# First stage of a two-layer graph kernel: f and the own term kept apart, VectorE scales the vector columns, later loads behind the first chunk

## The chip, the cores and the metric

One core of a Trainium2 chip. Times are device microseconds (us) of the whole kernel, and a lower time is better. The kernel before was run three times, and once more under the hardware profiler.

## What is computed

Two message-passing layers over a graph of 12500 nodes with 160 features each (64 scalars and 32 vectors of 3 components) and 200000 edges, sorted by destination. In a layer every node's row is multiplied by small matrices in two versions: f, which is gathered by the edges, and the own term, which stays with the node. Cut to what matters, for the first layer:

```python
sc_s, sc_v = _fctp_scalar_attr(xs, xv, Wsc0, Wsc1, a)    # own term
f_s, f_v = _fctp_scalar_attr(xs, xv, Wl1_0, Wl1_1, a)    # f
h = gelu(gelu(edge_scalar_attr @ Wfc1 / 8**.5) @ Wfc2 / 8.0)
w = h @ Wfc3 / 8.0
gs, gv = f_s[edge_src], f_v[edge_src]
mid = products of w, gs, gv and edge_attr                # per edge
ns = segment_sum(mid, edge_dst)                          # per node
x = layernorm(x + own term + alpha * (ns @ Wl2))
```

`_fctp_scalar_attr` multiplies scalars by one matrix, each of the three vector components by another, and the result by the node's attribute a and a constant. The second layer has the same form with one hidden layer and no alpha.

## The kernel before

**The first stage** is what the change touches. The host lays a node's features out as 96 vector columns and 64 scalar ones (D = 160). Nodes lie in NT = 98 tiles of 128, in 14 chunks of CH = 7 tiles. `chunks` writes chunks 0, 1, 12 and 13 out and puts the ten between them into a hardware loop. Chunks alternate between two buffers (index b).

For each chunk SyncE's queue (`load0`, L467, L468, L473) loads `xT1` (448 KB, the last 128 features, transposed), `xT2` (128 KB, the first 32 features of four tiles under one another, a "quad") and the rows of x (560 KB) into `rows_in`, whose rows are 161 floats apart. It waits with the first two for the matmuls of two chunks before, and with the third for the base rows of then.

TensorE (`chunk0`) does per tile one matmul of `xT1` by 256 weight columns into `row_ps`, two PSUM banks used in turn, which counts on `psum`; it waits for ScalarE's count `made` of two tiles before. In front of tiles 0 and 4 of a chunk it does one matmul of a quad (256 or 192 columns: four or three tiles with 64 each, the vector component held in the first 32 features) into `quad_ps`, two other banks. All matmuls are 32-bit, and a trace shows two records for each. Before the first it waits for the constants and for VectorE's scaling of the weights.

ScalarE (`scaled_rows`) takes each tile out of PSUM with two operations: L757 the quad's 64 columns of this tile, L758 the 256 row columns, both times the node's attribute. They go to `two[:, b, j, :, :]`, where the rows of f (index 0) and of the own term (index 1) alternate tile by tile, 160 floats each. At the chunk's end ScalarE waits for its own count, issues the store of f to DRAM (L762, 560 KB, from runs of 160 floats), and goes on to the next chunk once the store of two chunks before has landed (`out0`, `out1`) and the base rows of then are done (`base`).

GpSimd (`base_rows`, L536) adds own term and x into `base`, 1120 columns a chunk.

VectorE scales the weights of both layers (L1293 to L1301), sets five tiles to a constant, and runs `look_at_dst`: a test of the destination indices in a chain of 15 counted steps on tiles of 1568 columns. TensorE sums its outcome in one tiny matmul behind all chunks, VectorE makes a flag of it (L1311), and every engine then takes the fast or the general branch of the edge stage. SyncE starts its edge loads behind the flag.

The loads at the start: SyncE's queue issues constants (195 KB) and the first layer's weights (737 KB, 1474 columns) ahead of chunk 0; ScalarE's issues attributes (49 KB), `dst_all` and `first_all` (784 KB each), `bases` (98.5 KB) and the second layer's weights (737 KB). SP and ACT issue on two DMA queues, q1 and q10, which share the core's 16 DMA engines.

**The edge stage** of a layer runs 196 groups of 8 tiles of 128 edges: GpSimd gathers rows of f (L490, 8 issues a group), TensorE makes the edge weights and sums the products by destination, VectorE makes the products, and ScalarE applies the activations and empties PSUM. GpSimd's first gather waits for all 14 stores of f, so the stage stands behind the first one. The change touches it only in where `two` keeps the second layer's f (`block_scaled`).

Of the kernel before, what the change touches and what calls it, by code (L numbers as in the profile page):

```python
# [27 lines left out]
ALU = mybir.AluOpType  # L28
# [3 lines left out]
P = 128  # L32
# [3 lines left out]
DX = D - P  # L36
# [189 lines left out]
def build(nc, dram):  # L226
# [17 lines left out]
    with ExitStack() as ctx:  # L244
# [52 lines left out]
        two = sb("two", [P, 2, CH, 2, D])  # L297
# [22 lines left out]
        def turned2(blk):  # L320
# [10 lines left out]
            "consts_in", "bases_in", "attr_in", "memsets", "weights_in0", "weights_in1", "weights_scaled", "dst_in",  # L331
# [3 lines left out]
            "in0", "in1", "turned_in0", "turned_in1", "psum", "made", "base", "out0", "out1")}  # L335
# [121 lines left out]
        def _(sp):  # L457
            sp.dma_start(consts[:, :], dram["consts"]).then_inc(s["consts_in"], 16)
            sp.dma_start(wt[0][:, :], dram["w0"]).then_inc(s["weights_in0"], 16)

            def load0(i, b):
# [11 lines left out]
                sp.dma_start(rows_in[:, b, :, 0:D], x_in[:, k, :]).then_inc(n0[f"in{b}"], 16)  # L473

            for c in range(4):
                load0(c - c % 2, c % 2)
            with sp.Fori(2, CHUNKS // 2) as j:
                for b in range(2):
                    load0(j * 2, b)
# [50 lines left out]
        def _(pool):  # L530

            def base_rows(i, b):
# [3 lines left out]
                nc.gpsimd.tensor_tensor(base[:, chunk_cols(i, b), :], two[:, b, :, 1, :], rows_in[:, b, :, 0:D],  # L536
                                        ALU.add).then_inc(n0["base"], 1)
# [69 lines left out]
        def block_scaled(act, blk, j):  # L607
            n, ps, out = nb[0], bank[blk.banks[1 + j]], two[:, 0, blk.slot]
# [134 lines left out]
        def scaled_rows(act):  # L743

            def body(i, b):
# [540 lines left out]
        def _(dve):  # L1286
            for L in layers:
# [9 lines left out]
                if L.n == 0:  # L1297
                    last.then_inc(s["weights_scaled"], 1)
# [102 lines left out]
```

## Time and profile before

| | us |
|---|---|
| three runs, median (lowest, highest) | 4191.01 (4185.79, 4197.40) |
| the profiled execution, its own time | 4187.39 |
| its span, first to last instruction | 4185.50 |
| TensorE matmul busy | 3984.1, 95% |
| VectorE busy | 2742.3, 66% |
| ScalarE busy | 1677.5, 40% |
| GpSimd busy | 3069.1, 73% |
| mean granted TensorE clock | 0.945 of full |

Busy times count the instructions of an engine, not its waits, branches or DMA issues. Several engines are busy at once, so the shares add up to more than one. The views that answer what sets the end are the chain that ended last (followed back from the last instruction through what released each step) and the timeline of a stretch.

### The profile page before, as it was taken

The page shows a single profiled execution, that of the slowest core. Times are in us where ns is not written, and L with a number is a line of the kernel's source. Part 1 is how long each engine was busy: PE and PEld are TensorE (multiplying, and loading weights), DVE is VectorE, ACT ScalarE, POOL GpSimd, SP SyncE. Part 2 cuts the span into 40 slices and gives each one's busy share as a digit, 9 for nine tenths or more (in the row PEclk, how much of TensorE's full clock was granted, in tenths as well). Part 3 has the DMA queues.
Part 4 walks back from the last instruction along what each step waited for, and adds up shares of the span by engine and source line. Part 5 has one row for each costly group of instructions (what it writes and reads, how often), then busy time and mean ns, then how long its engine had stood idle before and what let it go on. Part 6 is the DMA issues. An engine that isn't in the chain of part 4 may idle for free.

```text
span 4185.5 us, 87280 instructions
## 1 busy us (share of the span) xinstructions
PE 3984.1 (95%) x21614; PEld 2963.5 (71%) x21614; DVE 2742.3 (66%) x9405; ACT 1677.5 (40%) x4599; POOL 3069.1 (73%) x3154
## 2 busy tenths in 40 slices
PE   7899999999999999999979998999999999999997
PEld 4677777777777777777756776777776677777766
DVE  2576767677676767767646666666666666666665
ACT  6244444444444444444423333333333333333333
POOL 2777777777777777777747777777777777777774
PEclk9899999999999999999979899989899988998998
DMA  8533333333333333333323333333333333333333
GB/s 260 155 92 93 88 94 89 91 90 91 93 87 93 90 90 89 91 93 88 92 61 88 89 91 88 92 91 87 92 88 91 90 91 90 87 91 88 92 88 69
DMA packets 409765, 396.94 MB, mean 95 GB/s; under 512 B 187184, under 2 KB 346032, under 8 KB 409712
## 3 DMA queue, kind: packets, MB, share of 16 engines
q0 software_dynamic: 150528, 257.10, 26.6%
q1 hardware_dynamic: 231584, 112.64, 10.8%
q10 hardware_dynamic: 27600, 26.60, 1.9%
q8 instruction: 20, 0.33, 0.0%
q14 instruction: 33, 0.27, 0.0%
HBM read 331.60 MB, written 64.43 MB: 95 GB/s over the span
## 4 chain that ended last, share of the span: by engine, by line
PE 52%; POOL 29%; issue 12%; DMA 3%; DVE 1%; ACT 1%; POOLq 0%; ACTq 0%; SPq 0%; DVEq 0%
PE bank L780 52%; POOL gath L490 29%; DMA gath<-f,ints 2%; DMA ysb<-in_y 1%; DVE prod L1003 0%; ACT two L758 0%; DMA f<-two 0%; PE bank L802 0%; PE bank L803 0%; DVE prod L1000 0%; DVE prod L1006 0%; DMA xT<-in_xT 0%; DVE stats L1041 0%; ACT two L757 0%; SPq L366 0%
## 5 line engine op out<-in xcount | busy, mean ns | idle before, releaser
L490 POOL DMA_INDIRECT gath<-f,ints x3136 | 3036.0, 968 | 1004.3 <-issue 972.0
L780 PEld LDWEIGHTS bank<-sel,prod 128*128 128x128 f32 x12544 | 1716.7, 200 | 645.0 <-DVE prod L1006 196.9
L780 PE MATMUL bank<-sel,prod 128*128 128x64 f32 x12544 | 1662.8, 278 | 133.9 <-DVE prod L1006 113.6
L780 PE MATMUL bank<-weights,h 128*128 128x384 f32 x3136 | 1414.2, 534 | 0.0
L1000 DVE TENSOR_TENSOR prod<-bank,gath 128x256 f32<-128x256 f32 x1568 | 663.9, 423 | 825.0 <-PE bank L780 791.9
L780 PEld LDWEIGHTS bank<-weights,h 128*128 128x128 f32 x3136 | 519.7, 198 | 362.7 <-issue 245.3
L987 DVE TENSOR_TENSOR gy<-gath,ysb 128x768 f32<-128x768 f32 x392 | 375.8, 959 | 413.3 <-DMA gath<-f,ints 412.5
L662 ACT ACTIVATE zsum<-bank 128x161 f32<-128x161 f32 x392 | 120.0, 306 | 1128.3 <-PE bank L780 1111.0
L1003 DVE TENSOR_TENSOR prod<-bank,gath 128x192 f32<-128x192 f32 x1568 | 545.1, 348 | 0.0
L574 ACT ACTIVATE h<-bank 128x512 f32<-128x512 f32 x588 | 351.2, 597 | 434.1 <-PE bank L780 425.5
L780 PE MATMUL bank<-ea,weights 32*128 32x512 f32 x784 | 453.1, 658 | 8.3 <-DMA ea<-in_ea 4.9
L567 ACT ACTIVATE zA<-bank 64x128 f32<-64x128 f32 x1568 | 427.6, 273 | 23.4
L559 ACT ACTIVATE zB<-bank 96x128 f32<-96x128 f32 (+1 forms) x784 | 211.7, 270 | 403.6 <-PE bank L780 393.4
L1006 DVE TENSOR_TENSOR prod<-bank,dots 128x64 f32<-128x64 f32 x1568 | 336.6, 215 | 0.0
L655 ACT ACTIVATE zrow<-bank 128x161 f32<-128x161 f32 x392 | 119.9, 306 | 410.8 <-PE bank L780 409.7
L1121 DVE TENSOR_TENSOR sel<-sel,ysb 128x512 f32<-128x512 f32 x392 | 267.7, 683 | 0.0
L780 PEld LDWEIGHTS bank<-weights,zA 128*128 128x128 f32 x1568 | 235.4, 206 | 0.0
L780 PE MATMUL bank<-weights,zA 128*128 128x97 f32 (+1 forms) x1568 | 232.8, 274 | 0.0
L780 PE MATMUL bank<-weights,zB 128*128 128x161 f32 x784 | 212.7, 355 | 3.7 <-ACT zA L567 3.6
L780 PE MATMUL bank<-h,weights 128*128 128x512 f32 x392 | 213.5, 627 | 0.7 <-ACT h L574 0.7
L780 PE MATMUL bank<-zrow,place 128*128 128x161 f32 x784 | 197.0, 334 | 0.4 <-ACT zrow L655 0.4
L995 DVE TENSOR_TENSOR dots<-dots,gy 128x256 f32<-128x256 f32 x392 | 167.3, 427 | 13.4
(76 smaller groups left out, 2534.0 us busy)
## 6 DMA issues: line engine op xcount, KB each, us to landing
gath<-f,ints POOLq DMA_INDIRECT x3136
acc<-zsum SPq DMA_DIRECT2D x392, 80.5 KB
rows_in<-acc SPq DMA_DIRECT2D x98, 161.0 KB, 2.9
ea<-in_ea SPq DMA_DIRECT2D x196, 64.0 KB
rows_in<-in_x SPq DMA_DIRECT2D x14, 560.0 KB, 4.6
f<-two ACTq DMA_DIRECT2D x14, 560.0 KB, 5.1
base<-base SPq DMA_DIRECT2D x14, 560.0 KB
xT<-base SPq DMA_DIRECT2D x49, 160.0 KB, 3.0
```

The costliest lines, as they stand in the source:

```text
L490: nc.gpsimd.indirect_dma_start(g_out, None, f_dram[l][:, :], bass.IndirectOffsetOnAxis(ap=idx, axis=0)).then_inc(done, 16)
L559: last = nc.scalar.activation(by_tile(cols, zB[rows, :]), cols(aggB_ps[rows, :], c), ACT.Copy)
L567: last = nc.scalar.activation(by_tile(cols, out), cols(bank_a[rows, :], c), ACT.Copy)
L574: return nc.scalar.activation(out, ps[:, :], L.func, scale=fan_in ** -0.5)
L662: nc.scalar.activation(zsum[:, g.b, :], z_ps[:, 0:ZW], ACT.Copy).then_inc(e["zsum"], 1)
L780: return nc.tensor.matmul(out, lhsT, rhs, start=start, stop=stop)
L987: return nc.vector.tensor_tensor(gy[:, :, :].rearrange("p t (c u) -> p t c u", c=3), rows[:, :, 0:DV].rearrange("p t (c u) -> p t c u", c= ...
L995: return nc.vector.tensor_tensor(out, out, gy[:, :, 2 * MV:DV], ALU.add)
L1000: nc.vector.tensor_tensor(out[:, :, 0:P].rearrange("p h (k u) -> p h k u", k=2), w3[:, :, 0:P].rearrange("p h (k u) -> p h k u", k=2), row ...
L1003: nc.vector.tensor_tensor(out[:, :, P:P + DV].rearrange("p h (c u) -> p h c u", c=3), w3[:, :, P:P + MV].unsqueeze(2).to_broadcast([P, 2, ...
L1006: return nc.vector.tensor_tensor(out[:, :, P + DV:PN], w3[:, :, P + MV:WN], dot, ALU.mult)
L1121: step(nc.vector.tensor_tensor(sel[:, d, :, 0:NB - 1, :], sel[:, d, :, NB - 1, :].unsqueeze(2).to_broadcast([P, TILES, NB - 1, SLOTS]), ys ...
```

## The change

- `two` becomes `[P, 2, 2, CH, D]`: for a buffer, all seven rows of f and then all seven of the own term. The store of f, `two[:, b, 0]`, and GpSimd's input are one run of 1120 floats per partition.
- The rows of x go to `xn`, whose rows lie without gaps, instead of `rows_in`.
- ScalarE keeps L758 alone. VectorE scales the vector columns: one operation for the quad of tiles 0 to 3 (256 columns) and one for tiles 4 to 6 (192), counted on the new semaphore `quads`. The store, the base rows and TensorE's reuse of a quad bank wait for `quads`.
- VectorE's program is written out by hand: `scaled_quads(dve, c)` for chunk c stands between the weight scaling, the memsets and the steps of the test. It waits for the same `out` and `base` counts as ScalarE.
- SyncE's queue starts with the node part of the first weights (512 columns), then chunks 0 and 1, then constants and the rest of the weights, on a semaphore of their own. TensorE's wait for the constants moves behind its chunks.
- ScalarE's loads of `dst_all`, `first_all`, `bases` and the second weights are issued behind the store of chunk 1.

The diff, without the declarations of semaphores and without the scaling code, which is moved into the two functions named here as it was:

```diff
-        two = sb("two", [P, 2, CH, 2, D])
+        two = sb("two", [P, 2, 2, CH, D])
...
-            sp.dma_start(consts[:, :], dram["consts"]).then_inc(s["consts_in"], 16)
-            sp.dma_start(wt[0][:, :], dram["w0"]).then_inc(s["weights_in0"], 16)
+            sp.dma_start(wt[0][:, 0:W_H1], dram["w0"][:, 0:W_H1]).then_inc(s["weights_in0"], 16)
 
             def load0(i, b):
...
-                sp.dma_start(rows_in[:, b, :, 0:D], x_in[:, k, :]).then_inc(n0[f"in{b}"], 16)
+                sp.dma_start(xn[:, b], x_in[:, k, :]).then_inc(n0[f"in{b}"], 16)
 
             for c in range(4):
                 load0(c - c % 2, c % 2)
+                if c == 1:
+                    sp.dma_start(consts[:, :], dram["consts"]).then_inc(s["consts_in"], 16)
+                    sp.dma_start(wt[0][:, W_H1:W_END], dram["w0"][:, W_H1:W_END]).then_inc(s["edge_weights_in0"], 16)
...
                 pool.wait_ge(n0["made"], i * CH + (b + 1) * CH)
-                nc.gpsimd.tensor_tensor(base[:, chunk_cols(i, b), :], two[:, b, :, 1, :], rows_in[:, b, :, 0:D],
-                                        ALU.add).then_inc(n0["base"], 1)
+                pool.wait_ge(n0["quads"], i * QUADS + (b + 1) * QUADS)
+                nc.gpsimd.tensor_tensor(base[:, chunk_cols(i, b), :], two[:, b, 1], xn[:, b], ALU.add).then_inc(n0["base"], 1)
...
                 for j in range(CH):
                     tile = b * CH + j
                     act.wait_ge(n0["psum"], i * CH + (tile + 1))
-                    attribute = attr[:, bass.ds((i + b) * CH + j, 1)]
-                    of_vx = quad_ps[j // QUAD][:, j % QUAD * 2 * DX:(j % QUAD + 1) * 2 * DX]
-                    nc.scalar.activation(two[:, b, j, :, 0:DX], of_vx.rearrange("p (a n) -> p a n", a=2), ACT.Copy, scale=attribute)
-                    nc.scalar.activation(two[:, b, j, :, DX:D], row_ps[tile % 2][:, 0:2 * P].rearrange("p (a n) -> p a n", a=2),
-                                         ACT.Copy, scale=attribute).then_inc(n0["made"], 1)
+                    nc.scalar.activation(two[:, b, :, j, DX:D], row_ps[tile % 2][:, 0:2 * P].rearrange("p (a n) -> p a n", a=2),
+                                         ACT.Copy, scale=attr[:, bass.ds((i + b) * CH + j, 1)]).then_inc(n0["made"], 1)
                 act.wait_ge(n0["made"], i * CH + (b + 1) * CH)
                 act.sem_inc(s["tick"], 1)
-                act.dma_start(f0_v[:, chunk_cols(i, b), :], two[:, b, :, 0, :]).then_inc(n0[f"out{b}"], 16)
+                act.wait_ge(n0["quads"], i * QUADS + (b + 1) * QUADS)
+                act.sem_inc(s["tick"], 1)
+                act.dma_start(f0_v[:, chunk_cols(i, b), :], two[:, b, 0]).then_inc(n0[f"out{b}"], 16)
+                if isinstance(i, int) and i == 0 and b == 1:
+                    act.dma_start(dst_all, dram["dst_all"]).then_inc(s["dst_in"], 16)
+                    act.dma_start(first_all, dram["first_all"]).then_inc(s["dst_in"], 16)
+                    act.dma_start(bases[:, :], dram["bases"]).then_inc(s["bases_in"], 16)
+                    act.dma_start(wt[1][:, :], dram["w1"]).then_inc(s["weights_in1"], 16)
...
         def _(act):
             act.dma_start(attr[:, :], dram["attr"]).then_inc(s["attr_in"], 16)
-            act.dma_start(dst_all, dram["dst_all"]).then_inc(s["dst_in"], 16)
-            act.dma_start(first_all, dram["first_all"]).then_inc(s["dst_in"], 16)
-            act.dma_start(bases[:, :], dram["bases"]).then_inc(s["bases_in"], 16)
-            act.dma_start(wt[1][:, :], dram["w1"]).then_inc(s["weights_in1"], 16)
             act.wait_ge(s["attr_in"], 16)
             scaled_rows(act)
...
-            pe.wait_ge(s["consts_in"], 16)
             pe.wait_ge(s["weights_scaled"], 1)
...
                         if reused(i) or b > 0:
-                            pe.wait_ge(n0["made"], i * CH + (b * CH - CH + min(CH, (q + 1) * QUAD)))
+                            pe.wait_ge(n0["quads"], i * QUADS + (b * QUADS - QUADS + q + 1))
                         mm(quad_ps[q][:, 0:cols], xT2[:, b, q, :], wt[0][:, W_N2:W_N2 + cols])
...
+            pe.wait_ge(s["consts_in"], 16)
             pe.wait_ge(s["span_step"], SPAN_STEPS)
             mm(z_ps[0:1, 0:1], worst[:, 14:15], ones[:, 0:1]).then_inc(s["span_sum"], 1)
...
+        def scale_node_weights(L):
...
+        def scale_edge_weights(L):
...
+        def scaled_quads(dve, c):
+
+            b = c % 2
+            if c >= 2:
+
+                dve.wait_ge(n0[f"out{b}"], c // 2 * 16)
+                dve.wait_ge(n0["base"], c - 1)
+            for q in range(QUADS):
+                lo, n = q * QUAD, min(QUAD, CH - q * QUAD)
+                dve.wait_ge(n0["psum"], c * CH + lo + 1)
+                attributes = attr[:, c * CH + lo:c * CH + lo + n].unsqueeze(1).unsqueeze(3).to_broadcast([P, 2, n, DX])
+                nc.vector.tensor_tensor(two[:, b, :, lo:lo + n, 0:DX],
+                                        quad_ps[q][:, 0:n * 2 * DX].rearrange("p (t a n) -> p a t n", t=n, a=2),
+                                        attributes, ALU.mult).then_inc(n0["quads"], 1)
+
+        @block.vector
+        def _(dve):
+            dve.wait_ge(s["weights_in0"], 16)
+            scale_node_weights(layers[0]).then_inc(s["weights_scaled"], 1)
+            dve.wait_ge(s["attr_in"], 16)
+            scaled_quads(dve, 0)
+            scaled_quads(dve, 1)
+            dve.wait_ge(s["edge_weights_in0"], 16)
+            scale_edge_weights(layers[0])
+            nc.vector.memset(zeros[:, :], 0.0)
+            nc.vector.memset(ones[:, :], 1.0)
+            nc.vector.memset(tT2[:, :, :], 0.0)
+            scaled_quads(dve, 2)
+            nc.vector.memset(carry[:, :, :], 0.0)
+            nc.vector.memset(ea[:, :, :], 0.0).then_inc(s["memsets"], 1)
+            scaled_quads(dve, 3)
...
             dve.wait_ge(s["dst_in"], 32)
             dve.wait_ge(s["bases_in"], 16)
+            dve.wait_ge(s["consts_in"], 16)
 
             link(nc.vector.tensor_tensor(span, dst_all, first_all, ALU.subtract))
+            scaled_quads(dve, 4)
             extreme(0, span, ALU.max)
             link(extreme(1, span, ALU.min))
+            scaled_quads(dve, 5)
 
             link(nc.vector.tensor_tensor(per_group(span), per_group(dst_all), of_groups(1), ALU.subtract))
+            scaled_quads(dve, 6)
...
             link(extreme(2, span, ALU.max))
...
+            scaled_quads(dve, 7)
             link(nc.vector.tensor_tensor(per_group(span), per_group(dst_all), of_groups(0), ALU.subtract))
+            scaled_quads(dve, 8)
...
+            scaled_quads(dve, 9)
...
+            scaled_quads(dve, 10)
...
-            look_at_dst(dve)
+            scaled_quads(dve, 11)
+            dve.wait_ge(s["weights_in1"], 16)
+            scale_node_weights(layers[1])
+            scale_edge_weights(layers[1]).then_inc(s["weights_scaled"], 1)
+            scaled_quads(dve, 12)
+            scaled_quads(dve, 13)
```

## Rows read from the trace of the kernel before

**Rows 1.** The page, the chain that ended last, share of the span by engine
```profile
PE 52%; POOL 29%; issue 12%; DMA 3%; DVE 1%; ACT 1%; POOLq 0%; ACTq 0%; SPq 0%; DVEq 0%
```

**Rows 2.** The chain in order of time, first stage: start us, us, what
```profile
2.12 9.54 DMA xT<-in_xT
...
104.06 3.52 DMA f<-two
```

**Rows 3.** Timeline, one chunk of the loop: start us, us, engine line op [idle before]
```profile
55.21 2.83 PE L780 MATMUL bank<-weights,xT 128*128 128x256 f32 x10 [1.33 <-ACT two L758]
...
56.03 0.31 ACT L757 ACTIVATE two<-bank,attr 128x64 f32<-128x64 f32 x1 [0.31 <-PE bank L780]
56.24 0.47 ACT L758 ACTIVATE two<-bank,attr 128x256 f32<-128x256 f32 x1
...
56.76 0.30 PEld L780 LDWEIGHTS bank<-weights,xT 128*128 128x128 f32 x2 [0.26 <-ACT two L758]
...
57.80 0.47 ACT L758 ACTIVATE two<-bank,attr 128x256 f32<-128x256 f32 x1
...
59.36 0.47 ACT L758 ACTIVATE two<-bank,attr 128x256 f32<-128x256 f32 x1
...
60.05 0.38 ACTq L762 DMA_DIRECT2D f<-two  x1
60.77 0.31 ACT L757 ACTIVATE two<-bank,attr 128x64 f32<-128x64 f32 x1 [0.94 <-PE bank L780]
```

**Rows 4.** Timeline of ScalarE, the stores of chunk 1 and chunk 11
```profile
27.41 0.40 ACTq L762 DMA_DIRECT2D f<-two  x1
...
92.37 0.38 ACTq L762 DMA_DIRECT2D f<-two  x1
```

**Rows 5.** DMA queues and landing times, 40 to 92 us
```profile
q1 hardware_dynamic: 9472, 9.23, 64.4%
q10 hardware_dynamic: 7296, 4.59, 27.7%
...
f<-two ACTq DMA_DIRECT2D x8, 560.0 KB, 5.1
```

**Rows 6.** DMA, 98 to 108 us, in 40 slices: busy tenths, GB/s
```profile
DMA  9843399999999200000000000000899999999354
GB/s 346 261 131 100 118 289 289 271 282 276 271 284 266 82 0 0 0 0 0 0 0 0 0 0 0 0 0 8 246 282 266 271 279 259 279 271 236 70 86 28
```

**Rows 7.** Two stretches of the start: busy of each engine, clock, DMA share, GB/s
```profile
2.00:5.00 3.00, 0.00 (x0) 0.00 (x0) 0.00 (x0) 0.00 (x0) 0.00 (x0) 1.00 0.97 330
8.00:9.00 1.00, 0.00 (x0) 0.00 (x0) 0.99 (x8) 0.00 (x0) 0.00 (x0) 1.00 1.03 430
```

**Rows 8.** Timeline, the start
```profile
1.66 0.45 ACTq L769 DMA_DIRECT2D resid<-in_first_all  x1
...
3.08 3.50 SPq L467 DMA_DIRECT2D xT<-in_xT  x1
...
13.92 1.28 ACT L757 ACT_TABLE_LOAD   x1 [13.92 <-PE bank L780]
```

**Rows 9.** DMA issues, 0 to 20 us: KB, us to landing
```profile
consts<-in_consts SPq DMA_DIRECT2D x1, 195.0 KB, 2.8
```

**Rows 10.** Timeline of VectorE, its test of dst
```profile
18.87 1.79 DVE L1255 TENSOR_TENSOR gath<-gath,resid 128x1568 f32<-128x1568 int32 x1
20.70 3.48 DVE L1251 TENSOR_REDUCE worst<-gath 128x1 f32<-128x1568 f32 x2
...
27.85 3.64 DVE L1262 TENSOR_TENSOR gath<-gath,bases 128x1568 f32<-128x1568 int32 x1
...
37.65 0.16 DVE L1282 TENSOR_TENSOR worst<-worst 128x1 f32<-128x1 f32 x1
```

**Rows 11.** Timeline of GpSimd, the base rows
```profile
27.45 2.39 POOL L536 TENSOR_TENSOR base<-two,rows_in 128x1120 f32<-128x1120 f32 x1 [3.32 <-ACT two L758]
```

**Rows 12.** The page, VectorE's product out of PSUM
```profile
L1000 DVE TENSOR_TENSOR prod<-bank,gath 128x256 f32<-128x256 f32 x1568 | 663.9, 423 | 825.0 <-PE bank L780 791.9
```

More of the change, by code:

```diff
@@ L330, in build @@
         s = {n: sem(n) for n in (
-            "consts_in", "bases_in", "attr_in", "memsets", "weights_in0", "weights_in1", "weights_scaled", "dst_in",
+            "consts_in", "bases_in", "attr_in", "memsets", "weights_in0", "edge_weights_in0", "weights_in1", "weights_scaled", "dst_in",
             "span_step", "span_sum", "flag_set", "tick")}
         n0 = {n: sem(f"n0_{n}") for n in (
-            "in0", "in1", "turned_in0", "turned_in1", "psum", "made", "base", "out0", "out1")}
+            "in0", "in1", "turned_in0", "turned_in1", "psum", "made", "quads", "base", "out0", "out1")}
         nb = [{n: sem(f"b{l}_{n}") for n in (
@@ L607, in block_scaled @@
         def block_scaled(act, blk, j):
-            n, ps, out = nb[0], bank[blk.banks[1 + j]], two[:, 0, blk.slot]
+            n, ps, out = nb[0], bank[blk.banks[1 + j]], two[:, 0, 0, PAIR * blk.slot:PAIR * blk.slot + PAIR]
             if j == 0 and blk.reused():
@@ L1233, in edge_dve_general @@
             all_blocks(dve, one)
-        def look_at_dst(dve):
+        def scale_node_weights(L):
+            w, own_s, own_v = wt[L.n], MS ** -0.5, MV ** -0.5
+            for f, c in ((1.0, 0), (L.own_scale, 1)):
+                a = W_N1 + c * P
+                nc.vector.tensor_scalar(w[:, a:a + 2 * MV], w[:, a:a + 2 * MV], own_v * f, None, ALU.mult)
+                nc.vector.tensor_scalar(w[:, a + 2 * MV:a + P], w[:, a + 2 * MV:a + P], own_s * f, None, ALU.mult)
+                of_vx = w[:, W_N2:W_H1].rearrange("p (q a n) -> p q a n", q=QUAD, a=2)[:, :, c, :]
+                last = nc.vector.tensor_scalar(of_vx, of_vx, own_v * f, None, ALU.mult)
+            return last
@@ new lines, in scale_edge_weights @@
+        def scale_edge_weights(L):
+            w = wt[L.n]
+            nc.vector.tensor_scalar(w[:, W_ZA1:W_ZB], w[:, W_ZA1:W_ZB], L.scale, None, ALU.mult)
+            nc.vector.tensor_scalar(w[0:DV, W_ZB:W_END], w[0:DV, W_ZB:W_END], L.scale, None, ALU.mult)
+            return nc.vector.tensor_scalar(w[DV:P, W_ZB:W_END], w[DV:P, W_ZB:W_END], L.scale * 3 ** -0.5, None, ALU.mult)
+        def scaled_quads(dve, c):
[10 more added lines that the diff above has]
+                                        attributes, ALU.mult).then_inc(n0["quads"], 1)
@@ L1283, in look_at_dst @@
             assert count[0] == SPAN_STEPS
-        @block.vector
-        def _(dve):
-            for L in layers:
-                dve.wait_ge(s[f"weights_in{L.n}"], 16)
-                w, own_s, own_v = wt[L.n], MS ** -0.5, MV ** -0.5
-                for f, c in ((1.0, 0), (L.own_scale, 1)):
-                    a = W_N1 + c * P
-                    nc.vector.tensor_scalar(w[:, a:a + 2 * MV], w[:, a:a + 2 * MV], own_v * f, None, ALU.mult)
-                    nc.vector.tensor_scalar(w[:, a + 2 * MV:a + P], w[:, a + 2 * MV:a + P], own_s * f, None, ALU.mult)
-                    of_vx = w[:, W_N2:W_H1].rearrange("p (q a n) -> p q a n", q=QUAD, a=2)[:, :, c, :]
-                    last = nc.vector.tensor_scalar(of_vx, of_vx, own_v * f, None, ALU.mult)
-                if L.n == 0:
-                    last.then_inc(s["weights_scaled"], 1)
-                nc.vector.tensor_scalar(w[:, W_ZA1:W_ZB], w[:, W_ZA1:W_ZB], L.scale, None, ALU.mult)
-                nc.vector.tensor_scalar(w[0:DV, W_ZB:W_END], w[0:DV, W_ZB:W_END], L.scale, None, ALU.mult)
-                last = nc.vector.tensor_scalar(w[DV:P, W_ZB:W_END], w[DV:P, W_ZB:W_END], L.scale * 3 ** -0.5, None, ALU.mult)
-            last.then_inc(s["weights_scaled"], 1)
-            nc.vector.memset(zeros[:, :], 0.0)
-            nc.vector.memset(ones[:, :], 1.0)
-            nc.vector.memset(tT2[:, :, :], 0.0)
-            nc.vector.memset(carry[:, :, :], 0.0)
-            nc.vector.memset(ea[:, :, :], 0.0).then_inc(s["memsets"], 1)
-            dve.wait_ge(s["consts_in"], 16)
-            look_at_dst(dve)
+            scaled_quads(dve, 11)
[4 more added lines that the diff above has]
+            scaled_quads(dve, 13)
             dve.wait_ge(s["span_sum"], 1)
```

## The prediction

> **What bounds it.** I read the chain that ended last first, because only work on it can move the end. Matmuls and the gathers' issue hold 81% of the span, and ScalarE's work on `two`, of which the first stage consists, about 1% [rows 1]. So this is an edit of the first stage alone, about 107.6 us up to the landing of the last store of f (104.06 + 3.52) [rows 2]. The edge stage begins behind it, since its gathers read f; what the first stage loses or gains shifts everything later by the same amount. One per cent is 42 us, and a measurement of this kernel can tell about 0.3%, 12.6 us, from no change; the whole question is whether the first stage becomes that much shorter.
>
> Next I read the chain in order of time for how the stage begins. The first matmul waits for its xT, 9.54 us in flight from its issue at 2.12 [rows 2]. Then I read the timeline of one chunk of the loop. TensorE and ScalarE hand each other two PSUM banks: the matmul of row tile 2 starts at 55.21, ScalarE scales its vector columns at 56.03 and its other columns at 56.24 for 0.47, and 0.05 later the matmul of row tile 4 may start, 56.76. Two tiles take 57.80 - 56.24 = 1.56 us: 0.82 from matmul to ScalarE, 0.21 for L757, 0.47 for L758, 0.05 back. At the chunk's end ScalarE finishes at 59.36 + 0.47 = 59.83, starts the store's issue at 60.05 and is back at work at 60.77 [rows 3]. From the store of chunk 1 to that of chunk 11, ten chunks, it is 92.37 - 27.41 = 64.96 us [rows 4], 6.50 each, and ScalarE's own sequence, not its busy share, makes them.
>
> Last I read the DMA, the rival bound. Over 40 to 92 us the two queues hold the engines 64.4 + 27.7 = 92.1% of the time; q10, with nothing but stores of f in it, moved 4.59 MB in 7296 packets, 629 bytes each, that is, one row of 160 floats at a time. A store lands a median 5.1 us after issue [rows 5], against the 6.5 us or so in which its buffer is wanted again. So DMA is near its limit, but no chunk in the loop waits for it in the chain.
>
> **The parts.** Sizes are against the profiled execution, 4187.39 us (span 4185.50).
>
> (a) The start. Before, the first xT stands behind consts (195 KB) and all weights (737 KB) on its queue, and beside 2452 KB on ScalarE's. After, there are 49 KB of attributes, 256 of the 737 KB of weights (512 of 1474 columns) and 576 KB of xT: 0.90 MB. The engines moved about 330 GB/s, 0.99 MB, between 2 and 5 us [rows 7], so this is through at 4.8; consts, the first load, landed 2.8 after an issue at 0.74 though its bytes are a small part of that [rows 9], and I allow 1.3 for landing: 6.1 instead of 11.8. The weights come first on the queue, so VectorE's six short scalings of them are done by then. consts and the other weights now follow chunk 1's x, and nothing on the path wants them. Gain **5.7**, bounds 4 (landing as slow as 7.8) and 7. The table load, 1.28, stays on the path [rows 8].
>
> (b) The cycle. L757 goes from ScalarE to VectorE. The pair of tiles then costs 0.82 + 0.47 + 0.05 = 1.34, say 1.35. Three such cycles lie in a chunk of 7 tiles: 3 x 0.21 = 0.63. At the boundary ScalarE starts with the row operation at once: 0.21 more. It has one more wait and one more count to step over; the 0.22 from 59.83 to 60.05 holds one such pair and the 0.34 behind the issue two waits with their count [rows 3], so 0.10. Net 0.74 a chunk, and 13 chunks (1 to 13) give **9.6**; chunk 0, where a slower TensorE covers part, **0.3**. A chunk of the loop goes from 6.50 to 5.76. Bounds for the 9.6: 5 (DMA, below) and 11 (the extra wait costs nothing). TensorE has room: 10 matmul records in 2.83 us, waits included [rows 3], which puts the 18 of a chunk under 5.1.
>
> (c) VectorE's new work costs two operations a chunk, 256 and 192 columns out of PSUM by an attribute. The nearest row is its product out of PSUM, 128x256 in 0.42 us [rows 12], so under 0.8 a chunk and 11 in all. It is hidden: TensorE asks for a quad bank only a chunk later, and the store and the base rows want both quads at the chunk's end, over 1 us after the second is written. The cover is thin in one place, because the test of dst, the memsets and the scaling of the second layer's weights now lie between these operations in VectorE's queue. The longest piece between two uses is two reductions, 3.48 us [rows 10]. The free part of a chunk on VectorE is 5.76 - 0.8 = 5.0, so it fits: **0**, bounds 0 and -2.
>
> While GpSimd's base rows ran at 27.45 for 2.39, VectorE's subtraction of two SBUF tiles, started at 27.85, took 3.64 instead of 1.79, and ended when GpSimd had been done for about as long as it takes alone [rows 10, 11]. So two-tile operations wait for the base rows. The new quad operation reads one input from PSUM, and no row shows such a one beside GpSimd. I bound it by both: 0, or a wait up to 2.3. Either is covered, because the first quad is ready as the base rows start, and TensorE wants its bank some 4 us later. The Trainium skill, "SBUF — State Buffer", section "SBUF: two separate sides", says that the pair of ports is an exclusive lock, taken by VectorE against a reading GpSimd only with two SBUF inputs; by that it would be 0.
>
> (d) ScalarE's four loads. They were issued at the start, in the shadow of (a); now they stand in ScalarE's queue between the store of chunk 1 and the work of chunk 2, where the path runs. One issue takes 0.45 and the next follows at once [rows 8]: 4 x 0.46 = **-1.85**. Should the queue refuse issues as SP's did at 3.08 (3.50 us), it would be 3.5 more; that one stood behind a load in pieces of one row, which the change makes seven times as long, so I don't take it.
>
> (e) What those loads do to the stores. Queue 10 then holds 560 KB of f and 2404 KB of loads, and the store of chunk 2 lines up behind them. Let S be the issue of store 1. Chunk 4 wants its buffer, freed by store 2, at S + 1.85 + 2 x 5.76 + 0.5 = S + 13.9. Until store 2 has landed the engines must move 3.03 MB, 0.57 MB of store 2, and some 2.6 MB of what SP loads meanwhile for chunks 3 to 5: 6.2 MB. At 430 GB/s, the rate of long loads [rows 7], that is 14.4, and 2.0 for start and landing: S + 16.4, a stall of **-2.5**. Bounds: 0 (most of the loads through before SP's next ones start) and -9.5 (289 GB/s: 9.23 + 4.59 MB in 52 us at 92.1% busy [rows 5]).
>
> (f) The tail. The last store goes out alone. It ran at 271 to 289 GB/s with the engines fully busy [rows 6], 2.0 of its 3.52 us; at 400 it is 1.4. **+0.5**, bounds 0 and 0.8.
>
> Sum: 5.7 + 9.6 + 0.3 - 1.85 - 2.5 + 0.5 = **11.8 us** saved. The profiled execution lies 3.6 below the median of the three runs (4191.01) and in their spread (4185.79 to 4197.40). From the one I get 4175.6, from the other 4179.2; I say **4178**.
>
> **Rivals.**
>
> *The DMA keeps its rate.* Long runs bring nothing, and 0.921 x 6.50 = 5.99 us of DMA a chunk becomes the floor [rows 5]. For: the engines are busy at 92% and the reads share them. Against: the same engines moved 430 GB/s in long packets [rows 7] and 280 in 640-byte ones [rows 6]. Then the cycle gives 13 x 0.51 = 6.6 instead of 9.6, the backlog in (e) costs about 5 and the tail nothing: 5.7 + 6.6 + 0.3 - 1.85 - 5 = 5.8 saved, 4183. The Trainium skill, "DMA: Bandwidth & Descriptors", section "Specifications", puts the smallest transfer for line rate at 512 bytes or more; by that rule the 640-byte rows are at line rate already and this rival holds. The row of the lone store speaks against it.
>
> *No backlog.* The four loads go through while SP pauses: 11.8 + 2.5 = 14.3 saved, and up to 16 with a start at its better bound: 4174.
>
> *VectorE's queue sets the chunk.* It executes in order. If a piece of the test stands before a quad whose store ScalarE has reached, ScalarE waits at the chunk's end with the next chunk behind it. Its price is at most the whole test, from 18.87 to 37.81, 18.9 us [rows 10], and some five waits of 2.4 behind the base rows, 12: 31, against 11.8 saved, 19 slower, 4208. It decides once a piece with its wait exceeds the free 5.0. A subtraction behind the base rows, 1.8 + 2.4 = 4.2, does not; two reductions would, 3.5 + 2.4, if they waited for GpSimd too. That is why I give it little.
>
> *It doesn't do what it says*: the runs could still be cut at 640 bytes. That is the first rival's time.
>
> **The numbers.** Forecast as in the sum 0.70, its own range 8 to 15 saved (4174 to 4181); DMA keeps its rate 0.15; no backlog 0.10; VectorE 0.05. Over 12.6 us saved: four in ten of the first and the third whole, with the noise of two medians: 0.40. Slower by over 0.3%: 0.04, most of the VectorE case. Within 0.3%: 0.56. The range reaches from 4170 (17 to 19 saved, the good bounds of (a) and (e)) to 4188 (2 saved, the bad ones or the first rival on a high run).
>
> **What would show it.** First matmul near 6.1 us; ScalarE's row operations 1.35 apart for two tiles in the loop; stores of f some 5.8 apart; four issues of 0.46 behind the second store, and behind them one wait of 2 to 3 us for `f<-two` before chunk 4; q10 in packets of 4480 bytes and a DMA share near 75% with over 280 GB/s; VectorE's quad operations of 0.42 and 0.35; the last store landing in about 3.0; the first gather near 97.5 instead of 109.48. It is wrong if the chunks stay over 6 us with the DMA share over 0.9, if ScalarE's wait ahead of a store is for VectorE, or if the edge stage behind does not keep its length.

## The result, and the profile after

The changed kernel takes a median of 4179.9 us in 20 runs (4173.12 to 4193.72), the one before 4188.68 (4182.64 to 4200.70). The medians are 8.8 us apart. The ratio is 0.9983, 95% interval 0.9975 to 0.9991, which is 7.1 us less, or 3.8 to 10.5 by the interval: within 0.3%, as was held likeliest. The forecast of 4178 stood on 11.8 us of saving, more than the interval allows; the first stage gave 7.9. That 4178 and 4179.9 lie so close is in part luck, as the part on the sum below says.

The page after, its span and the chain that ended last, by engine:

```profile
span 4183.2 us, 87271 instructions
...
PE 48%; POOL 31%; issue 14%; DMA 4%; DVE 2%; ACT 1%; POOLq 0%; SPq 0%; ACTq 0%; DVEq 0%
```

As in [rows 1], nothing here tells of the stage. The place where the stage hands over does: the first gather on GpSimd, at 109.48 before. The timeline of GpSimd after, with the base rows of one chunk and that gather:

```profile
50.25 2.55 POOL L539 TENSOR_TENSOR base<-two,xn 128x1120 f32 x1 [5.29 <-ACT two L756]
...
101.61 1.09 POOL L492 DMA_INDIRECT gath<-f,ints  x1 [2.23 <-issue]
```

The first gather comes 7.87 us earlier, and the 7.1 us by the ratio agree. One profiled execution isn't a measure of the total: its span is only 2.3 shorter than before, within the spread of runs. For the same reason the prediction's sign that the edge stage keeps its length can't be read here: from the first gather to the end it is 4185.5 - 109.48 = 4076.0 before and 4183.2 - 101.61 = 4081.6 after, and the 20 runs of either kernel spread over 18 us or more. So below the stage is read from the first gather, and the time from the ratios.

The chain in order of time, first stage (start us, us, what), answers to [rows 2]:

```profile
1.65 4.43 DMA xT<-in_xT
...
18.94 0.34 ACTq L762
19.31 0.46 ACTq L764
19.79 1.38 ACTq L765
21.20 0.78 ACTq L766
22.01 0.99 ACTq L767
23.52 0.48 ACT two L756
...
36.23 6.70 DMA xT<-in_xT
...
79.45 6.83 DMA xT<-in_xT
...
96.89 2.83 DMA f<-two
```

The first xT lands at 6.08. Behind store 1 (18.94) stand four issues on ScalarE's queue that last 0.46, 1.38, 0.78 and 0.99, and ScalarE takes up chunk 2 only at 23.52. Then two transposed loads of 6.7 and 6.8 us are on the path, ahead of chunks 5 and 12. No store is waited for until the last one, 2.83.

The timeline of ScalarE, chunk 2 and one steady chunk, answers to [rows 3]:

```profile
23.52 0.84 ACT L756 ACTIVATE two<-bank,attr 128x256 f32<-128x256 f32 x2 [4.76 <-issue]
...
30.46 0.37 ACTq L762 DMA_DIRECT2D f<-two  x1
...
57.10 0.84 ACT L756 ACTIVATE two<-bank,attr 128x256 f32<-128x256 f32 x2 [1.13 <-DVE two L1263]
58.46 0.91 ACT L756 ACTIVATE two<-bank,attr 128x256 f32<-128x256 f32 x2 [0.52 <-PE bank L781]
59.82 0.91 ACT L756 ACTIVATE two<-bank,attr 128x256 f32<-128x256 f32 x2 [0.45 <-PE bank L781]
61.18 0.47 ACT L756 ACTIVATE two<-bank,attr 128x256 f32<-128x256 f32 x1 [0.46 <-PE bank L781]
62.03 0.34 ACTq L762 DMA_DIRECT2D f<-two  x1
63.10 0.84 ACT L756 ACTIVATE two<-bank,attr 128x256 f32<-128x256 f32 x2 [1.44 <-DVE two L1263]
```

Two row operations start 58.46 to 59.82, 1.36 apart (1.56 before). In steady chunks the stores are 5.69 and 5.97 apart in turn, 5.83 on average, against 6.50. The rows at 57.10 and 63.10 name VectorE, because ScalarE's wait for `quads` stands last at a chunk's end. But VectorE's operation had ended at 54.41 (it is shown under (c) below), so it held nothing up: the 1.13 and 1.44 are ScalarE's own way over the waits and the store's issue, 0.94 in [rows 3].

Chunk 2 takes 30.46 - 23.52 = 6.94 from its first operation to its store, a steady chunk 62.03 - 57.10 = 4.93. Three stretches of the changed kernel (busy of PE, PEld, DVE, ACT and POOL, then granted clock, DMA share, GB/s) show what differs:

```profile
20.00:24.00 4.00, 0.00 (x0) 0.00 (x0) 0.00 (x0) 0.48 (x2) 1.43 (x1) 0.90 0.84 250
24.00:30.00 6.00, 5.96 (x14) 4.63 (x15) 1.92 (x3) 2.65 (x6) 0.00 (x0) 0.50 1.02 421
...
44.00:45.00 1.00, 1.00 (x4) 0.55 (x2) 0.35 (x1) 0.33 (x1) 0.96 (x1) 0.50 0.95 319
```

TensorE did nothing from 20 to 24 us, its granted clock went to 0.90 in that stretch and was 0.50 from 24 to 30, 1.2 GHz of 2.4, the lower of its two levels. Before, the stage ran at 1.00. The same came back at chunk 5: TensorE had waited 1.51 us for xT and started at 43.05, and the granted clock was 0.50 from 44 to 47. So a late xT cost a slower TensorE behind it too.

| store of chunk | before | after | gained so far |
|---|---|---|---|
| 0 | 21.76 | 14.09 | 7.67 |
| 1 | 27.41 | 18.94 | 8.47 |
| 2 | 33.92 | 30.46 | 3.46 |
| 4 | 47.03 | 42.53 | 4.50 |
| 5 | 53.35 | 50.36 | 2.99 |
| 11 | 92.37 | 85.34 | 7.03 |
| 12 | 98.24 | 91.93 | 6.31 |
| 13 | 104.06 | 96.89 | 7.17 |

The table is the result in short. Chunks 4 and 6 to 11 give 0.63 to 0.72 each, chunk 1 gives 0.80, chunk 3 0.38 and chunk 13 0.86. Three (2, 5 and 12) give nothing and take 5.0, 1.5 and 0.7 back. Most of what the start wins is lost at chunk 2.

### The profile page after: what moved, and what is told of

It reads as the page before. It is cut to its first block, busy times and chain, and to the rows that moved or that the text cites. A ratio compares the mean times of both kernels' runs of the same rounds, so it can differ in the third digit from the quotient of the medians.

```text
span 4183.2 us, 87271 instructions
## 1 busy us (share of the span) xinstructions
PE 3987.2 (95%) x21614; PEld 2969.8 (71%) x21614; DVE 2751.3 (66%) x9433; ACT 1659.9 (40%) x4501; POOL 3077.3 (74%) x3154
## 4 chain that ended last, share of the span: by engine, by line
PE 48%; POOL 31%; issue 14%; DMA 4%; DVE 2%; ACT 1%; POOLq 0%; SPq 0%; ACTq 0%; DVEq 0%
PE bank L781 47%; POOL gath L492 31%; DMA gath<-f,ints 2%; DMA ysb<-in_y 1%; DVE prod L1004 0%; DMA xT<-in_xT 0%; ACT two L756 0%; DVE prod L1007 0%; DVE stats L1042 0%; PE bank L803 0%; DVE prod L1001 0%; PE bank L804 0%; SPq L366 0%; POOLq L130 0%; DVE dots L993 0%
```

## The experiments

Unless said otherwise an edit is made in the changed kernel. All compute the full result, but the one with idle matmuls adds work that nobody reads. Ratios are against the kernel before. A first gather is from one execution. Up to the end of chunk 1, e11 is the changed kernel to the letter, and yet its store 1 comes at 19.93 against 18.94; so two first gathers that differ by 1 us or less are not told apart here.

| experiment | first gather, us | ratio, 95% interval |
|---|---|---|
| changed kernel | 101.61 | 0.9983 (0.9975 to 0.9991) |
| e1 loads at the start | 102.90 | 0.9981 (0.9972 to 0.9991) |
| e2 loads on SyncE's queue | 98.49 | 0.9975 (0.9965 to 0.9985) |
| e3 short runs | 101.12 | 0.9983 (0.9974 to 0.9993) |
| e4 quads on ScalarE | 106.30 | 1.0005 (0.9995 to 1.0015) |
| e5 small xT load first | 103.78 | 0.9984 (0.9970 to 0.9997) |
| e6 only x in short runs | 101.77 | 0.9978 (0.9967 to 0.9989) |
| e7 loads spread on SyncE's | 101.91 | 0.9972 (0.9960 to 0.9984) |
| e8 the same, short runs | 96.88 | 0.9978 (0.9967 to 0.9988) |
| e9 loads on GpSimd's, short runs | 97.94 | 0.9974 (0.9964 to 0.9984) |
| e10 the same, long runs | 100.00 | 0.9982 (0.9970 to 0.9994) |
| e11 idle matmuls in the pause | 105.98 | none, one execution |
| e12 only the quads moved | 101.52 | 0.9987 (0.9977 to 0.9997) |

**Which part wins: e12 and e4.** e12 keeps of the change only VectorE's quads and the order of VectorE's program (and TensorE's wait for the constants behind its chunks).

```diff
+            sp.dma_start(consts[:, :], dram["consts"]).then_inc(s["consts_in"], 16)
+            sp.dma_start(wt[0][:, :], dram["w0"]).then_inc(s["weights_in0"], 16)
...
-        two = sb("two", [P, 2, 2, CH, D])
+        two = sb("two", [P, 2, CH, 2, D])
```

> Of the change only the move of the vector columns to VectorE, with the order of VectorE's program that goes with it: loads in the order of before, all at the start, 640-byte pieces. Theory (this part is worth 0.6 to 0.7 a chunk, and the moved loads give back behind store 1 what they win at the start): first matmul near 11.8, stores 5.87 apart in the loop, no wait for xT, first gather at 100.5 to 102, which is where the changed kernel with all its parts stands (101.61); time 0.9975 to 0.9985 of before. Rival (the order of the loads is what wins): first gather at 104 to 107.

Its waits in the chain:

```profile
2.11 9.38 DMA xT<-in_xT
...
84.89 6.62 DMA f<-two
...
96.10 3.53 DMA f<-two
```

From store 1 to store 11 it is 58.91 us, 5.89 a chunk, and the first gather stands at 101.52, where the whole change stands: this part alone is worth 8.0 us of stage. The time, 0.9987, is a little above the 0.9975 to 0.9985 expected. VectorE's queue is on this kernel's path once, between stores 2 and 3: the memset of `ea`, 0.99 us, stands ahead of chunk 3's first quad operation. The two stores are 6.01 apart all the same. e4 undoes the part and keeps the rest.

```diff
+                    nc.scalar.activation(two[:, b, :, j, 0:DX], of_vx.rearrange("p (a n) -> p a n", a=2), ACT.Copy, ...)
```

> The changed kernel with ScalarE scaling the vector columns again, one operation per tile, and no quad operations on VectorE; layout and order of loads as changed. Theory (the chunk is ScalarE's sequence, 0.21 per two tiles and 0.21 at the boundary, less 0.1 for a wait): chunks in the loop 6.5 us apart instead of 5.83, first gather 8 to 9 us later than 101.61, near 110, which is where the kernel before stands (109.48). Rival (the DMA's rate was the bound and long runs lifted it): chunks under 6.2 apart, first gather before 106.

Steady chunks are 6.27 to 6.73 apart (one is 6.87), 6.48 on average without that one, as in the kernel before, so the cycle is ScalarE's sequence and not the DMA's rate. The first gather, at 106.30, is 4.7 later than with the quads on VectorE, not the 8 to 9 I expected. The chunks at which the changed kernel loses show why: chunk 5 takes 6.27 here against 7.83 there, chunk 2 11.07 against 11.52. A slower ScalarE covers part of the late xT, so the costs don't simply add up. The time is 1.0005 (0.9995 to 1.0015), though a first gather 3.2 us earlier than before would make 0.9992. That lies outside the interval, and no run shows where the rest went.

**What long runs bring: e3, e6, e5.** e3 sets both layouts back.

```diff
-        two = sb("two", [P, 2, 2, CH, D])
+        two = sb("two", [P, 2, CH, 2, D])
...
-                sp.dma_start(xn[:, b], x_in[:, k, :]).then_inc(n0[f"in{b}"], 16)
+                sp.dma_start(rows_in[:, b, :, 0:D], x_in[:, k, :]).then_inc(n0[f"in{b}"], 16)
```

> The changed kernel with f and own term alternating tile by tile again and x in the rows of 161, so 640-byte pieces for x and f; all else as changed. Theory (long runs raise the DMA rate): packets on q10 640 bytes again, a DMA share over 0.95 in 50 to 80 us against about 0.89, chunks 5.9 to 6.1 instead of 5.83 us apart, the last store lands in 3.5 instead of 2.8: first gather 2 to 4 us later than 101.61. Rival (ScalarE's sequence sets the chunk alone and the runs bring nothing): 5.83 apart as before and first gather within 1 us of 102.3.

DMA queues from 50 to 80 us, packets, MB and share of 16 engines, first of e3 and then of the changed kernel (compare [rows 5]):

```profile
q1 hardware_dynamic: 6024, 5.90, 71.8%
q10 hardware_dynamic: 4560, 2.87, 30.1%
```

```profile
q1 hardware_dynamic: 2162, 5.82, 66.1%
q10 hardware_dynamic: 720, 2.87, 23.2%
```

For nearly the same bytes q10's packets are 0.6 KB against 4 KB on average, and the share is 102% against 89%. So long runs do free the engines. They free no time: chunks are 5.87 apart against 5.83, and the first gather is 101.12 without them, no later than with them. In e3 no xT lands late in the loop, which pays for a last store that is 0.70 slower and for a late one ahead of chunk 13. In e6 only x is short, and the store long: one late xT, 6.74, ahead of chunk 12.

> The changed kernel with x read into the rows of 161 again (640-byte pieces), the store of f left in long runs. Theory (the long pieces of the store crowd the small xT load): landings of 6 us and more for xT stay, one to three waits of TensorE, first gather within 1.5 us of 101.61. Rival (the long x load, which sits in the same queue as xT, causes them): no landing over 5 us after the start, chunks at 5.83 throughout, as with both short, first gather near 99.

Over all kernels: the chains of the five with short stores (before, e3, e8, e9, e12) hold no xT past 30 us, and those of all nine with long stores hold one to three of 6.3 us or more, against a usual 3.6. It goes with the store's layout: e6 has one with x short. (No kernel had x long and the store short.) The same shows off the chain, too: from 30 to 90 us the small load, issued second, lands a median 5.0 us after its issue in the changed kernel, 4.0 in e6 and 3.6 in e3. e5 tests how.

```diff
-                sp.dma_start(xT1[:, b], ...)
                 sp.dma_start(xT2[:, b], ...)
+                sp.dma_start(xT1[:, b], ...)
```

> The changed kernel with one swap: of a chunk's two transposed loads, the small one (128 KB, 1024-byte pieces) is issued ahead of the large one (448 KB, 3584-byte pieces). Theory (the small load, issued last, meets the store of f, whose pieces are now 4480 bytes, and each of its pieces waits for one of those, so that it lands in 6.7 to 7 us in some chunks, which is what TensorE waited for in chunks 5 and 12): the 128 KB load lands within 3.6 us throughout, no wait of TensorE for xT above 0.5 us after the first, chunk 5 and chunk 12 take 5.8 and 5.0 instead of 7.8 and 6.6, first gather near 98.5. Rival (the late landing is of whichever transposed load comes last, or of a DMA engine that lags for another cause): the same number of landings over 6 us, now of the 448 KB load, and first gather at 101 to 103.

Issues of xT in e5 from 10 to 96 us: KB each, median us to landing.

```profile
xT<-in_xT SPq DMA_DIRECT2D x12, 448.0 KB, 5.8
xT<-in_xT SPq DMA_DIRECT2D x12, 128.0 KB, 3.4
```

The small load now lands in 3.4 and the large one in 5.8, and the late landings stay (6.50, 6.74 and 6.31 in the chain). My theory, that small pieces wait for long ones in turn, falls; the rival, that the load issued last is late, holds. A long store makes the second of the two loads late; by what means stays open.

**Where the four loads belong: e1, e2, e7, e8, e9, e10.** e1 issues them at the start again.

> The changed kernel with ScalarE's four loads issued at the start again, behind the attributes; all else as changed. Theory: their place behind store 1 cost 3.6 us of issue on ScalarE's queue, about 1.5 us more because TensorE's granted clock fell in the pause, and some 2 us of late xT for chunk 5. So without them behind store 1, chunk 2 takes about 5.8 instead of 11.5 us (store 1 to store 2), no clock below 1.00 in 20 to 30 us; but the first matmul waits beside 2.4 MB of other loads, near 9 to 10 us instead of 6.2. First gather near 98, 3 us earlier than 101.61. Rival (the pause was the DMA's backlog and comes with these bytes wherever they stand): first gather at 101 to 103.

Store 1 to store 2 is 5.77 and the clock stays at 1.00 from 20 to 30 us: the loss at chunk 2 is theirs. But the first matmul comes at 9.22, chunks 3 and 10 wait for late xT and take 8.47 and 8.60, and the first gather is 1.3 later, in the rival's range. e2 puts them on SyncE's queue behind the weights, e7 one after another behind chunks 1, 2 and 3.

```diff
+                    sp.dma_start(dst_all, dram["dst_all"]).then_inc(s["dst_in"], 16)
+                elif c == 2:
+                    sp.dma_start(first_all, dram["first_all"]).then_inc(s["dst_in"], 16)
+                elif c == 3:
...
```

> The changed kernel with the same four loads on SyncE's queue, behind the constants and the rest of the weights, ahead of chunk 2's xT; all else as changed. Theory (what hurt is that ScalarE issued them on the path): the first matmul stays near 6.2 us, the second store near 18.9, chunk 2 takes 5.8 to 7, the DMA hole at 10 to 14 us is filled; first gather near 96 to 97, 5 us earlier than 101.61. Rival (backlog): chunk 2's xT queues behind 2.4 MB and lands near 19 instead of 17, chunk 2 starts 2 us late, and first gather is near 99.

> The changed kernel with the four loads on SyncE's queue one after another behind chunks 1, 2 and 3 (dst, first, then bases and the second weights). Theory (cost of their place is ScalarE's issue, 3.6 us, the fallen clock, 1.6, and not their bytes): store 1 to store 2 takes 5.8 to 6.3 instead of 11.5, granted clock 1.00 in 20 to 30 us, no wait over 1 us for xT in chunks 2 to 4, first gather at 96 to 97. Rival (their 2.4 MB cost time wherever they lie, by delaying xT or a store): 3 to 5 us of waits between stores 1 and 5, first gather at 99 to 101.

The chain of e2 holds this in front of chunk 2:

```profile
13.00 8.22 DMA xT<-in_xT
```

ScalarE's issues are gone, and now chunk 2's xT stands behind 2.4 MB in the same queue: 10.54 between stores 1 and 2. In e7 the same happens one chunk later, 11.11 between stores 2 and 3. Both forecasts failed toward the rival (e7, at 101.91, went past its 101): a later place in the queue of xT moves the wait and doesn't remove it.

e8 is e7 with short runs, e9 has the loads on GpSimd's own queue, which nothing else uses in this stage, and e10 is e9 with long runs.

```diff
+            pool.wait_ge(n0["turned_in0"], 32)
+            pool.dma_start(dst_all, dram["dst_all"]).then_inc(s["dst_in"], 16)
+            pool.dma_start(first_all, dram["first_all"]).then_inc(s["dst_in"], 16)
...
```

> The same spread loads with f and own term alternating and x in rows of 161 again, 640-byte pieces. Theory (long runs leave the DMA idle at times but cost late xT landings, short ones keep it at full share without any): steady chunks 5.87 apart, no wait for xT after the first, one wait for a store near the end as in the kernel before, last store 0.7 later to land; first gather at 95.5 to 97, no later than with long runs. Rival (with 2.4 MB more to move the short pieces run out of rate): stores 2 to 5 over 6.3 apart, first gather 2 to 4 us later than with long runs.

> ScalarE's four loads on GpSimd's own DMA queue, issued once chunk 0's xT has landed; 640-byte pieces for f and x again; all else as changed. Theory (the loads cost time where another transfer stands behind them in a queue, a store on ScalarE's or xT on SyncE's, and where ScalarE spends its time on issuing them; short pieces give no late xT): nothing stands behind them, the DMA hole at 10 to 14 us takes them; first matmul near 5.5, store 1 near 18.5, store 1 to store 2 in 5.8 to 6.3, steady 5.87, one late store near the end as before (1.3); first gather at 93 to 94.5, time 0.9955 to 0.9970 of before. Rival (the bytes cost time on any queue, by the engines' rate): 3 us or more of waits between stores 1 and 4, first gather at 96.5 to 98.

> The same with the changed kernel's long runs for f and x. Theory (long pieces of the store bring late xT landings, near 6.7 us, in one to three chunks, 2 to 3 us of wait each): store 1 to 2 as with short pieces, then one to three chunks of 7.5 to 8.7 instead of 5.83, last store lands in 2.8 instead of 3.5; first gather at 94 to 98, later than with short pieces by 0.5 to 4. Rival (those late landings came from the backlog of the four loads): none, first gather 1 us earlier than with short pieces.

DMA steps in the chains past 14 us, short of the last store, of e8, e9 and e10:

```profile
18.21 9.31 DMA f<-two
...
79.66 7.24 DMA f<-two
```

```profile
15.04 5.82 DMA xT<-in_xT
...
80.74 7.26 DMA f<-two
```

```profile
20.27 7.18 DMA xT<-in_xT
...
52.35 6.69 DMA xT<-in_xT
...
77.90 6.81 DMA xT<-in_xT
```

From store 1 to store 4 it is 17.9 us in e12, which has these loads at the start and no late xT. The others take 19.9 (e9), 20.5 (e10), 20.8 (e8), 22.9 (e7), 22.2 (e2) and 23.6 (the changed kernel), and e3, the changed kernel with short runs, 23.4. Compared at one length of run, a queue of their own saves 3.5 us (e3 to e9) and 3.1 (the changed kernel to e10) of what their place behind store 1 costs. With short runs 2.0 remain against e12. The rival puts them down to the bytes. That is likely and not shown: e9 also has the constants and most of the first weights behind chunk 1, and its granted clock was 0.66 from 20 to 24 us, where e12 had 1.00.

Of the three forecasts of a first gather, e8's (95.5 to 97) came true with 96.88. e9's (93 to 94.5) missed, and 97.94 lies in the rival's range, though not with the 3 us of waits that the rival asked for. e10's (94 to 98) missed with 100.00; its late xT landings came as forecast. Long runs cost 2.06 in e10 against e9 and 5.0 in e7 against e8. e8 and e9 shorten the stage by 4.7 and 3.7 us beyond the changed kernel; their ratios, 0.9978 and 0.9974, don't separate from 0.9983.

**What the clock costs: e11.**

```diff
+            for _ in range(9):
+                mm(z_ps[:, 0:2 * P], wt[0][:, W_N1:W_N1 + P], wt[0][:, W_N1:W_N2])
```

> The changed kernel with nine matmuls of weights by weights into an unused bank between TensorE's chunks 1 and 2; their result is read by nobody. They run while ScalarE issues its four loads. Theory (1.6 of the 5.7 us that chunk 2 takes too long are a TensorE at half its granted clock after it had been idle 4.5 us): granted clock 1.00 in 20 to 30 us instead of 0.66; from ScalarE's first operation of chunk 2 to store 2 it takes 5.2 to 5.5 us instead of 6.94; the four issues still take 3.6. Rival (chunk 2 is slow because the DMA delays its data, or because the loads contend with TensorE): still 6.5 to 7 us there.

The same two stretches as above, now of e11, and ScalarE's chunk 2:

```profile
20.00:24.00 4.00, 4.00 (x20) 3.54 (x19) 0.00 (x0) 0.00 (x0) 2.43 (x1) 1.00 0.93 248
24.00:30.00 6.00, 4.94 (x20) 3.00 (x19) 3.12 (x5) 3.13 (x7) 1.02 (x1) 1.00 1.02 422
```

```profile
24.17 0.84 ACT L756 ACTIVATE two<-bank,attr 128x256 f32<-128x256 f32 x2 [4.43 <-PE bank L781]
...
29.07 0.37 ACTq L762 DMA_DIRECT2D f<-two  x1
```

The clock stays at 1.00, and the chunk takes 29.07 - 24.17 = 4.90, as a steady one does, instead of 6.94: the slow clock cost 2.0 there. The stage won nothing by it. Chunk 4's xT was now issued earlier and landed no earlier, and TensorE waited for it:

```profile
28.89 7.85 DMA xT<-in_xT
...
36.86 2.05 PE L781 MATMUL bank<-weights,xT 128*128 128x256 f32 x6 [2.80 <-DMA xT<-in_xT]
```

In the changed kernel that load was issued at 30.27 and landed after 6.0, at 36.3; here it landed at 36.74. Behind the wait of 2.80 us the granted clock was 0.50 from 38 to 44, so that the lower clock came after all, two chunks later. Stores 3 and 4 are 10.76 apart, and the stage was the longest of all experiments but e4.

## The prediction against it, point by point

(a) **The start, 5.7**: 11.79 to 6.21 is 5.6. Right; the other kernels with this start have their first matmul at 5.26 to 5.96 (7.37 with the small xT first, 9.22 with the four loads beside it).

(b) **The cycle, 9.6 and 0.3**: 1.36 for the pair against 1.35, 0.67 a chunk against 0.74, because the chunk's end costs slightly more. The step holds. Chunk 0 gained 7.67 - 5.6 = 2.1, not 0.3, and that is chance. In e11, which has the same program up to there, it gained 0.3: store 0 is at 15.08, 9.65 behind the first matmul, against 7.88 in the changed kernel and 9.97 before. The same 18 matmul records, of the changed kernel and of e11:

```profile
10.17 4.52 PE L781 MATMUL bank<-weights,xT 128*128 128x256 f32 x18 [1.05 <-ACT two L756]
```

```profile
9.39 6.29 PE L781 MATMUL bank<-weights,xT 128*128 128x256 f32 x18 [1.05 <-ACT two L756]
```

They take 4.52 us in the changed kernel, e2, e5, e7 and e8, and 6.1 to 6.7 in e1, e3, e6, e9, e10 and e11. The granted clock reads 1.00 in both groups, so why TensorE was slower stays open.

(c) **VectorE, 0**: right. The timeline of VectorE after, chunk 0's first operation and a later chunk's two:

```profile
8.37 0.42 DVE L1263 TENSOR_TENSOR two<-bank,attr 128x256 f32<-128x256 f32 x1 [3.99 <-PE bank L781]
...
50.50 0.42 DVE L1263 TENSOR_TENSOR two<-bank,attr 128x256 f32<-128x256 f32 x1 [0.40 <-PE bank L781]
54.05 0.36 DVE L1263 TENSOR_TENSOR two<-bank,attr 128x192 f32<-128x192 f32 x1 [3.12 <-PE bank L781]
```

The one at 50.50 runs inside GpSimd's base rows of 50.25 to 52.80 and takes 0.42, as at 8.37, before GpSimd's first base rows. So an operation with one input in PSUM doesn't wait there. This agrees with the Trainium skill, "SBUF — State Buffer", section "SBUF: two separate sides", by which such a VectorE operation gets in GpSimd's way only with two SBUF inputs. The VectorE rival has no place in the changed kernel's chain. The base rows take 2.55 against 2.39 [rows 11], off the path.

(d) **Four issues, -1.85**: the step that was mis-sized most. They took 3.61. I priced them by rows of an idle queue [rows 8] and dismissed SP's 3.50 us row, because it stood behind short pieces. The length of the pieces was not what mattered: in e3, behind a store in 640-byte pieces, the four took 0.58, 1.35, 0.67 and 0.71, 3.31 in all. And TensorE's pause brought the lower clock, which no step held: 2.0 more by e11. Together they make most of the 5.7 us by which chunk 2 exceeds a steady one.

(e) **Backlog, -2.5 as a wait for store 2**: the mechanism named did not come. No store was waited for in the loop; the waits were for xT, and chunks 5 and 12 took some 2.0 and 1.6 us too long, 3.6 in all, with a lower clock in the first. That the size came near 2.5 is luck, for the cause was another: a late second load beside a long store. An early store was waited for in e8 alone (9.31 us, the row at 18.21), where the four loads were on SyncE's queue.

(f) **The tail, +0.5**: 3.52 to 2.83, 0.7.

**The rivals.** That the DMA keeps its rate and holds a chunk at 5.99 is refuted twice: long runs lower the share from 102% to 89%, and even with short ones e3's chunks are 5.87 apart. So 0.921 x 6.50 was no floor; a share near 1 did not mean that no more went through. By the Trainium skill, "DMA: Bandwidth & Descriptors", section "Specifications", pieces of 512 bytes or more run at line rate. The shares don't fit that, as about the same bytes held the engines longer in 640-byte pieces. Yet one consequence of the rival was right for another reason: without the long runs the stage is no slower. I had counted long runs as what makes the 9.6 possible; e12 shows that the cycle needs no more rate than the short ones have. "No backlog" was right in that no store was waited for, and didn't save its 14.3 because the pause came on ScalarE's queue instead. Of the signs, three missed: the DMA share was 89% and not 75%, the issues lasted up to 1.38 and not 0.46, and the first gather came at 101.61 and not 97.5.

The sum: 7.67 + 0.7 - 0.5 (what stores 0 to 13 lost between them) = 7.87, against 11.8. Of the 3.9 missing, (d) and its clock account for 3.8, (b) for 0.8 in steady chunks and (e) for some 1.1, less 1.7 and 0.2 that chunk 0 with the start and the tail gave beyond their terms. So a gain by chance hid part of the loss: with chunks 0 and 1 as in e11 the stage would have gained 6.9. The forecast of 4178 was 4189.2, midway between the profiled execution and the median of three, less 11.8 and rounded up; the kernel before came out at 4188.68 and the saving at 8.8 by the medians. The time lay in the range though the saving was three quarters of the forecast.

## What to carry to other kernels

A load taken out of the start is not free where it lands: price its issue by a row taken behind a loaded queue, ask what stands behind it in its queue, and give it a queue in which nothing urgent follows. A pause of TensorE costs twice, once as time and once as clock after it; but removing one pause can bring the next, as e11 shows. And a lower DMA share is worth nothing while another engine's sequence sets the pace: here one part of the change, 0.65 us a chunk on ScalarE, gave 8.0 us of stage by itself, and the whole change 7.9. Last, run the same program twice before reading small differences: here its first two chunks alone differed by 1 us.

## What was not expected of the hardware

- DMA issues on ScalarE's queue lasted 0.45 each at the start and up to 1.38 behind a store (1.51 in e11).
- With stores of f in 4480-byte pieces the later of two transposed loads landed in 6.3 to 7.1 us in one to three chunks of every kernel past 30 us; with 640-byte pieces none such is in a chain there. The chain of every kernel with short stores, and of some with long ones, holds one late store of 6.2 to 7.3 us ahead of chunk 13 (before, the one issued at 92.37 [rows 4], 6.36). Neither is explained.
- The granted clock was 0.50 for 6 us after 4 us without a matmul, for 6 us after a wait of 2.80 (e11), and for 3 us after one of 1.51.
- The first 18 matmul records behind ScalarE's start took 4.5 or 6.3 us in the same program, both at a granted clock that reads 1.00. It is not explained.
